# Nine experts by one choice per token: all experts with a mask, or tokens gathered by expert into sixteen slots

**Profiler page.** The page is one execution under the profiler, slowest core; times in us unless marked ns, Lnnn a source line. Parts: engine busy times, 40 slices in busy tenths (PEclk is TensorE's granted clock), DMA queues, the critical chain, the costliest instruction groups (busy, mean ns, idle before and its releaser), DMA issues. The chain is left out here.

```text
span 787.4 us, 20398 instructions
## 1 busy us (share of the span) xinstructions
PE 750.5 (95%) x8258; PEld 585.7 (74%) x8258; DVE 385.9 (49%) x934; ACT 338.2 (43%) x695; POOL 188.1 (24%) x252
## 2 busy tenths in 40 slices
PE   5999999999999999999999999989999998999994
PEld 3777778778877877887787787777877775767673
DVE  5544424342452444244343436766666775543445
ACT  3445444443544444354444445424455445521211
POOL 0001001010010010010000202465767651791004
PEclk9999999999999999999999999999999999999998
DMA  9211110111011011101101113310000022100011
GB/s 330 68 53 55 54 55 8 48 53 53 0 53 53 9 45 53 53 0 53 53 16 37 54 53 107 110 42 3 0 1 2 3 70 82 40 1 0 1 55 54
DMA packets 9472, 37.05 MB, mean 47 GB/s; under 512 B 2633, under 2 KB 2889, under 8 KB 6482
## 3 DMA queue, kind: packets, MB, share of 16 engines
q1 hardware_dynamic: 9426, 36.42, 13.5%
HBM read 34.32 MB, written 2.10 MB: 46 GB/s over the span
## 5 line engine op out<-in xcount | busy, mean ns | idle before, releaser
L95 PE MATMUL pj<-W_hi 128*128 128x512 f32 x512 | 209.3, 409 | 9.8 <-DVE W_lo L595 9.8
L97 PE MATMUL pj<-W_lo,W_hi 128*128 128x512 f32 x512 | 201.2, 393 | 0.0
L96 PE MATMUL pj<-W_hi,W_lo 128*128 128x512 f32 x512 | 200.2, 391 | 0.0
L95 PEld LDWEIGHTS pj<-W_hi 128*128 128x128 f32 x512 | 96.8, 189 | 40.9 <-issue 22.5
L97 PEld LDWEIGHTS pj<-W_lo,W_hi 128*128 128x128 f32 x512 | 96.7, 189 | 21.7
L96 PEld LDWEIGHTS pj<-W_hi,W_lo 128*128 128x128 f32 x512 | 97.1, 190 | 18.0
L236 POOL COPY q_b<-Q_T 128x128 f32 (+1 forms) x32 | 9.3, 291 | 416.5 <-PE tp L359 349.0
L493 ACT ACTIVATE K<-pj,bk 128x512 f32<-128x512 f32 x64 | 44.1, 689 | 136.6 <-PE pj L97 136.6
L655 DVE CUSTOM_DVE_ANT_0 m_flat<-sc,mask 128x257 f32<-128x257 f32 x64 | 25.3, 424 | 115.6 <-PE tp L359 94.3
L508 ACT ACTIVATE p_flat<-m_flat,nmax 128x257 f32<-128x257 f32 x128 | 63.8, 501 | 24.5 <-DVE nmax L655 24.5
L500 ACT ACTIVATE V<-pj 128x512 f32<-128x512 f32 x64 | 38.2, 598 | 73.8 <-PE pj L97 72.5
(11 more groups left out here) (293 smaller groups left out, 1323.1 us busy)
## 6 DMA issues: line engine op xcount, KB each, us to landing
raw<-ctx_dram SPq DMA_DIRECT2D x15, 1024.0 KB, 4.8
raw<-w_dram SPq DMA_DIRECT2D x6, 768.0 KB, 4.4
raw<-w_dram SPq DMA_DIRECT2D x4, 1024.0 KB, 4.8
x_nat<-x_dram SPq DMA_DIRECT2D x2, 1024.0 KB, 11.9
out_dram<-raw SPq DMA_DIRECT2D x8, 256.0 KB, 2.0
raw<-wk_dram SPq DMA_DIRECT2D x2, 512.0 KB, 5.7
p_flat<-ctx_dram SPq DMA_DIRECT2D x2, 512.0 KB, 7.0
m_flat<-wv_dram SPq DMA_DIRECT2D x1, 1024.0 KB, 10.1
```

The source lines that it names most:

```text
L95: eng.matmul(out, a_hi, b_hi, start=first, stop=False)
L96: eng.matmul(out, a_lo, b_hi, start=False, stop=False)
L97: return eng.matmul(out, a_hi, b_lo, start=False, stop=last)
```

**Timings so far.**

- time, median of 3 (lowest to highest): 788.02 us (787.61 to 789.76)
- profiled execution: its own time, its span: 788.92 us, 787.4 us
- TensorE busy (share of the span), matmuls: 750.5 us (95%), 8258
- VectorE busy: 385.9 us (49%)
- ScalarE busy: 338.2 us (43%)
- GpSimd busy: 188.1 us (24%)
- bytes moved by the DMA queues: 37.05 MB, mean 47 GB/s
- granted TensorE clock, mean over the span: 0.991 of full speed

**Computes.**

```python
def _L0_ffn_ref(x, mix_kernel, W1, b1, W2, b2, Wo1, bo1, Wo2, bo2, gamma, beta):
    x_mixed = _mix(x, mix_kernel)               # each token with its two neighbours of the sequence
    h = jnp.einsum('bsd,pdm->bspm', x_mixed, W1) + b1
    stacked_paths = jnp.einsum('bspm,pmd->bspd', h, W2) + b2
    scores = jnp.tanh(x_mixed @ Wo1 + bo1) @ Wo2 + bo2
    idx = jnp.argmax(scores, axis=-1)
    weights = jax.nn.one_hot(idx, P, dtype=stacked_paths.dtype)     # P = 9
    collapsed = jnp.einsum('bspd,bsp->bsd', stacked_paths, weights)
    return _layernorm(x + collapsed, gamma, beta)
...
x = x + _L0_attn_ref(_layernorm(x, axis=-1), ...)
x = x + _L0_ffn_ref(_layernorm(x, axis=-1), ...)
```

**Patch.** The choice of all 1024 tokens is made first. A count by expert gives each token a place in a list in which each expert's tokens begin at a new block of 128; the blocks in use (at most 8 + 9 - 1 = 16) become sixteen slots. Each token's row of 1536 numbers (its mixed row, its normalized row, its x with beta) is stored to device memory, and an indirect DMA on GpSimd gathers the 128 rows of a slot, seven slots deep. A slot is transposed, goes through its one expert with fp32 matmuls (no split into parts), with the weights addressed by a register read from a list, gets its norm, and is scattered to the output by token. Expert weights are loaded whole, in six transfers, and are no longer split. The gate is fp32 too, in four groups of tiles (4, 2, 1, 1). The order of the pieces after the last attention tiles is new, and `idle(5)` puts five matmuls on TensorE whose result nobody reads.

```diff
+        NS = NT + E - 1
+        GROUPS = ((0, 4), (4, 6), (6, 7), (7, 8))
+        PLACED = ((0, 4), (4, 6), (6, 8))
+        rows = nc.dram_tensor("rows", (T, 3 * D), F32).ap()
+        slots = [sq_v[:, :], qk_qT[:, :], xm[:, 0, 0:3 * D], O_flat[:, 0:3 * D], O_flat[:, 3 * D:6 * D],
+                 raw[:, 0, 0:3 * D], raw[:, 1, 0:3 * D]]
+        RING = len(slots)
...
 # GpSimd
+            def gather(k):
+                need(eng, fin, k - RING + 1)
+                eng.indirect_dma_start(slots[k % RING], None, rows,
+                                       bass.IndirectOffsetOnAxis(to_slot[:, k:k + 1], 0)).then_inc(slot_in[k % RING], 16)
...
+            eng.wait_ge(rows_in, 2 * NT * 16)
+            eng.wait_ge(z_stored, (NT + 1) * 16)
+            eng.wait_ge(found_dve, GATHER)
+            for k in range(RING):
+                gather(k)
+            for k in range(NS):
+                make_root(k)
+                if k:
+                    scatter(k - 1)
+                    if k + RING - 1 < NS:
+                        gather(k + RING - 1)
+            scatter(NS - 1)
...
 # TensorE
             def hidden(k):
...
-                for c in range(CT):
-                    mm = three(eng, ph(k)[:, :], w1(0, e, c), w1(1, e, c), xm_hi[:, c, :], xm_lo[:, c, :],
-                               c == 0, c == CT - 1)
+                w_at = eng.value_load(at[0:1, NS + k:NS + k + 1], min_val=0, max_val=2 * 3 * D + 2 * P)
+                eng.wait_ge(xT_out, k + 1)
+                need(eng, h_out, k - 1)
+                eng.matmul(h_bank(k), of_slot[:, k:k + 1].broadcast_to([KB, P]), biases[:, 0:P], start=True, stop=False)
+                for c in range(CT):
+                    mm = eng.matmul(h_bank(k), x_T(k)[:, c * P:(c + 1) * P], w1_all[:, bass.ds(w_at + c * 3 * P, P)],
+                                    start=False, stop=c == CT - 1)
                 mm.then_inc(h_done, 1)
...
-                mm = three(eng, pa[:, t, :], h_hi[slot][:, cols], h_lo[slot][:, cols], w2(0, e), w2(1, e), False, e == E - 1)
...
+            def outputs(k):
+                w_at = eng.value_load(at[0:1, k:k + 1], min_val=0, max_val=(E - 1) * D)
+                eng.wait_ge(hT_out, k + 1)
+                need(eng, mean_made, k - 1)
+                eng.matmul(y_bank(k), of_slot[:, k:k + 1].broadcast_to([KB, P]), biases[:, P:P + D], start=True, stop=False)
+                eng.matmul(y_bank(k), h_T(k), w2_all[:, bass.ds(w_at, D)], start=False, stop=True).then_inc(y_done, 1)
...
+            census()
+            ranks()
+            map_tiles(2)
+            slot_lists()
+            idle(5)
+            x_transposes(0)
             hidden(0)
+            for k in range(1, NS):
+                if k == 1:
+                    x_transposes(1)
+                h_transpose(k - 1)
+                if k + 1 < NS and k > 1:
+                    x_transposes(k + 1)
+                hidden(k)
+                if k == 1:
+                    x_transposes(2)
+                outputs(k - 1)
+            h_transpose(NS - 1)
+            outputs(NS - 1)
...
 # ScalarE
+            for k in range(1, NS):
+                hT_evac(k - 1)
+                if k + 1 < NS and k > 1:
+                    xT_evac(k + 1)
+                h_evac(k)
+                if k == 1:
+                    xT_evac(2)
+                if k > 1:
+                    deviations(k - 2)
...
 # VectorE
+            choose(2)
+            choose(3)
+            find_places(2)
+            find_blocks()
+            mark_places(2)
+            list_blocks()
+            list_tokens()
+            for k in range(NS - 1):
+                residual(k)
+                centre(k)
+                if k:
+                    finish(k - 1)
```

More of the change, by code:

```diff
@@ L86, in build @@
         seen = sem("pe_seen"), sem("dve_seen"), sem("pool_seen")
[L87 to L90, removed]
+        with ExitStack() as attention:
+            W_both = sb("W_both", [P, 2, 5, CT * D], F32R, attention)
+            W_hi, W_lo = W_both[:, 0], W_both[:, 1]
+            cross_attention(nc, io, x_nat, ident, O_T, raw, W_hi, W_lo, bv, bo, o_b, o_first, w_in, whi, wlo, seen)
+        experts = sb("experts", [P, 2, 5, CT * D])
+        self_attention_and_experts(nc, io, out, x_nat, ident, O_T, raw, W_both, experts, bv, bo, o_b, first_pair, w_in, whi, wlo, seen)
 def three(eng, out, a_hi, a_lo, b_hi, b_lo, first, last):
@@ new lines, in slot, with mixed_rows, result, x_T @@
+        def slot(k, part):
+            return slots[k % RING][:, part * D:(part + 1) * D]
+        def mixed_rows(u):
+            return xm[:, u // NH, u % NH * D:(u % NH + 1) * D]
+        def result(k):
+            return xm[:, 1, k % NH * D:(k % NH + 1) * D]
+        def x_T(k):
+            return (e, e_T)[k % 2]
+        def h_rows(k):
+            return z3s[:, k % 2 * P:(k % 2 + 1) * P]
+        def h_T(k):
+            return z3s[:, (2 + k % 2) * P:(3 + k % 2) * P]
+        lists = (pw[0], pt[0], pw[0], pt[0])
@@ new lines, in self_attention_and_experts, with last_bank, rows_bank, xT_bank @@
+        places = (pw[0], pt[0], pw[0])
+        found = pw[0]
+        map_bank, census_bank = pa[:, 2, :], pw[1]
+        def last_bank(c):
+            return pw[1] if c < 2 else pt[1]
+        def rows_bank(u):
+            return pa[:, (0, 1, 3)[u % 3], :]
+        def xT_bank(k):
+            return pt[(k + 1) % 2][:, :]
+        def h_bank(k):
+            return (pw[0][:, 0:P], pa[:, 0, 0:P])[k % 2]
+        def hT_bank(k):
+            return (pw[1][:, 0:P], pa[:, 1, 0:P])[k % 2]
+        def y_bank(k):
+            return pa[:, 2 + k % 2, :]
@@ new lines, in at_rows, with z_rows, x_rows, m_rows @@
+            def at_rows(u, part):
+                return rows[u * P:(u + 1) * P, part * D:(part + 1) * D]
+            def z_rows(u):
+                eng.wait_ge(z3_made, u + 2)
+                eng.dma_start(at_rows(u, 1), z3s[:, :]).then_inc(z_stored, 16)
+            def x_rows(u):
+                eng.wait_ge(xb_made, u + 1)
+                eng.dma_start(at_rows(u, 2), x_nat[:, u, :]).then_inc(rows_in, 16)
+            def m_rows(u):
+                eng.wait_ge(rows_out, u + 1)
+                eng.dma_start(at_rows(u, 0), mixed_rows(u)).then_inc(rows_in, 16)
@@ new lines, in _ @@
+            eng.sem_inc(z_stored, 16)
+            for u in range(5):
+                z_rows(u)
+                if u:
+                    x_rows(u - 1)
+            eng.wait_ge(wo_done, NT)
+            load(0)
+            z_rows(5)
+            eng.wait_ge(qkv_done, 3 * NT - 2)
+            load(1)
+            eng.wait_ge(qkv_done, 3 * NT - 1)
+            load(2)
+            x_rows(4)
+            x_rows(5)
+            eng.wait_ge(x1b_made, NT)
+            eng.dma_start(gamma, row_on_all(io["gamma"])).then_inc(exw_in, 16)
@@ L975, in _ @@
+            z_rows(6)
+            m_rows(0)
+            z_rows(7)
+            for u in range(1, 5):
+                m_rows(u)
+            x_rows(6)
+            x_rows(7)
+            for u in range(5, NT):
+                m_rows(u)
         @block.gpsimd
@@ new lines, in _, with make_root @@
+            mix_end()
+            with_beta(NT - 1)
+            def gather(k):
+                need(eng, fin, k - RING + 1)
+                eng.indirect_dma_start(slots[k % RING], None, rows,
+                                       bass.IndirectOffsetOnAxis(to_slot[:, k:k + 1], 0)).then_inc(slot_in[k % RING], 16)
+            def make_root(k):
+                one = slice(k, k + 1)
+                eng.wait_ge(variance_made, k + 1)
+                eng.tensor_tensor(root[:, one], root_in[:, one], power[:, 0:1], ALU.pow).then_inc(root_made, 1)
@@ L1220, in z3_transposes @@
                 u = it - 3
+                last = isinstance(it, int) and it > NT + 1
                 eng.wait_ge(z3_made, u + 2)
-                if isinstance(it, int) and it > NT:
+                if last:
                     eng.wait_ge(x2_made, NT)
-                    eng.wait_ge(parts_made, 3 * CT * u + 1)
+                    eng.wait_ge(parts_made, 3 * CT * (NT - 1) + 1)
                 else:
@@ L1227, in z3_transposes @@
                 for c in range(CT):
-                    mm = eng.transpose(z3_bank(it)[:, c * P:(c + 1) * P], z3s[:, c * P:(c + 1) * P], ident[:, :])
+                    bank = last_bank(c) if last else pt[1]
+                    mm = eng.transpose(bank[:, c * P:(c + 1) * P], z3s[:, c * P:(c + 1) * P], ident[:, :])
                 mm.then_inc(z3T_done, 1)
@@ L1274, in gate_scores @@
-            def gate_scores(hf):
-                eng.wait_ge(th_made, hf + 1)
-                for t in range(NH):
-                    mm = eng.matmul(pg[hf][:, t * E:(t + 1) * E], th[:, t * P:(t + 1) * P], wo2[:, :], start=True, stop=True)
-                mm.then_inc(gs_done, 1)
-            def choice_transposes(hf):
-                eng.wait_ge(choice_made, hf + 1)
-                for t in range(NH):
```

(208 more changed lines are left out.)

695 lines of the change are left out of this document (292 added, 403 removed).

**Forecast.** TensorE was taken to bound the kernel's end before; transfers and GpSimd would pace the slots after. Last projection near 650 us, 22 us to slots at 672, 64 us to 736, 6 us end: 742 us, range 718 to 768.

**Outcome.** New time over old: 0.9698, so faster.

With the change the kernel takes 765.34 us (median of 4, 762.86 to 766.02); the kernel before, beside it on the same chip, took 788.75 us (median of 4). The ratio is 0.9698 with a 95% interval of 0.9671 to 0.9725: 23 us faster, half of what was forecast.

The account below looks back on a forecast made before the run.

Parts of the forecast that it names:

- the reason: From 640 us to the last matmul near 778 us TensorE sets the time, sending all tokens through all nine experts.
- all four terms of the sum: Last attention projection near 650 us, 22 us to the first slot, 64 us of slots, 6 us end.
- the start of the serial stretch: Last attention projection near 650 us, since three experts' hidden rows no longer stand ahead of it.
- From there to the first slot: Norm, mixing, gate, choice, places, lists and first landing: some thirty short dependent steps, 22 us, slots starting at 672.
- The slots: Sixteen slots at about 4 us, paced by transfers and GpSimd, TensorE 3.0 us each: 64 us, ending at 736.
- The tail: After the slots: last residual, norm and store take 6 us, as the 8 us end does now.
- The strongest way to slower: Gathers land one by one, about 8 us a slot, TensorE at 0.51 clock: 128 us, giving 806 us; slower 0.07.
- What was removed: After 640 us: 432 expert matmuls of 0.40 us (87 us twice); with gate, spreading, biases some 190 us of TensorE work.

**Why the prediction came out as it did.**

The forecast was 742 us (718 to 768) against 788; measured were 765.3 us. The direction and the reason held; the gain was half of the one forecast, 23 us in place of 46, because all four terms of the sum were too small, the first by much.

**Main cause of the gain.** TensorE sends each token through one expert in place of nine, and at the end of this kernel it had been busy nearly all the time. Behind the last self-attention projection, which starts its final add at 660.8 us in both kernels, 126.6 us were left before and 102.3 us after; TensorE was busy for 113 of them before and 79 after. When each expert product of the slots was computed twice, the kernel took 784.1 us, 0.995 of the time before: with TensorE's arithmetic put back to 5.1 us a slot the gain is all but gone, although the splits, masks and spreading that the change took off the other engines were still gone. When only eight of the sixteen slots were computed, it took 733.9 us: a slot costs 3.8 us.

**The step that failed: the start of the serial stretch.** The forecast put the last attention projection near 650 us, because three experts' hidden rows no longer stand ahead of it on TensorE. Its result was taken at 660.86 us, as before (660.78). The trace before shows what these rows could give back. The last tile's softmax was ready at 649.3 us and its weighted sum began behind hidden rows and a spreading product at 651.07; the low part of the sum was ready at 653.7 us and the projection began behind the same at 655.92:

```profile
648.60 0.71 DVE L1675 STREAM_TRANSPOSE e_T<-e 128x512 f32<-128x512 f32 x1
650.76 0.38 PE L1301 MATMUL pw<-choice_b,sel 9*128 9x512 bf16 x1
651.07 1.29 PE L1215 MATMUL pa<-e_T,v 32*32 32x32 f32 x128
653.03 0.69 DVE L1679 TENSOR_TENSOR o_lo<-pa,o_hi 128x512 fp32r<-128x512 f32 x1 [0.47 <-ACT o_hi L1440]
655.92 0.50 PE L95 MATMUL pw<-Wp_hi,o_hi 128*128 128x512 f32 x1
```

That is 1.8 and 2.2 us of waiting, 4 us and not ten. The kernel after has these 4 us, but its scores ended 4.2 us later (648.8 against 644.6 us): they began 1.9 us later, the last of it behind four products of the gate, and TensorE stood for 2.14 us in the middle of them with no releaser in the profile. Here softmax, weighted sum and projection follow at once:

```profile
648.43 0.41 PE L1307 MATMUL pa<-k_T,qk_qT 32*32 32x32 f32 x27 [2.14 <-issue]
652.84 0.71 DVE L1839 STREAM_TRANSPOSE e_T<-e 128x512 f32<-128x512 f32 x1
653.69 1.28 PE L1320 MATMUL pa<-e_T,sq_v 32*32 32x32 f32 x128 [0.26 <-DVE e_T L1839]
656.39 0.50 PE L96 MATMUL pw<-W_both,o_hi 128*128 128x512 f32 x1 [0.21 <-DVE o_lo L1843]
```

In both kernels VectorE took the finished projection late, by 1.8 us before and 1.4 us after, behind work on hidden rows and weight parts before, behind steps of the lists after. With gate, choice and lists left out altogether the projection came at 664.4 us, not earlier. 11 of the 21 us between the forecast and the measured span are this term. What the pause of 2.14 us waits for stays open.

**From there to the first slot: 22 forecast, 24.7 measured.** The forecast had some thirty short dependent steps; the chain has some fifty (VectorE's choice and place steps are 0.15 to 0.25 us each), then 5.3 us from the first gather's issue to TensorE's first transposes. The choice is not what the stretch mostly consists of: with it left out, the last projection and the first gather were still 14.0 us apart in place of 19.4.

**The slots: 64 forecast, 67.6 measured, pace near, with one thing missing.** The forecast said about 4 us a slot, set by transfers and GpSimd's two lists. TensorE alone needs 3.37 us a slot (3.0 were estimated), and so it goes for the third to fifth slot, which had been fetched ahead. From then on a gather waits for its buffer: the slot seven ahead of it must be finished, and GpSimd must have written that slot's scatter list, behind the power of the slot that follows. The chain runs power (0.56), scatter list (1.06), gather list (1.2), landing (7.0 us). In the last fourteen steps, all at full clock, a slot took 3.67 us; with plain stores from another queue in place of the scatters it took 3.37 us there, and the kernel 753.9 us. With three of a slot's four hidden products left out it took 763.4 us: where the clock was full, TensorE then rested a fifth of the time, nearly all of it waiting for gathers. Missing from the sum was the clock: in the profiled execution the first two slots ran at the lower level, 1.2 GHz (0.50 of full from 690 to 698 us, after TensorE had been busy for 1.3 us of each 2 us from 686 to 690). From the first gather's issue to the fifth residual (VectorE's add of an output product) it took 31.3 us, where two other programs that are the same up to there, one with plain stores and one with eight slots, had the full clock from 690 us on and took 27.1 and 26.9 us. What decides which of the two an execution gets is not shown.

The Trainium skill's page "DMA: Bandwidth & Descriptors", section "Anatomy of one DMA — SWDGE (gpsimd) path", puts a DMA issued from GpSimd at about 2.0 us and the bytes at 436 GB/s; for 768 KB that makes an estimate of 3.8 us. This trace has 5.3 us for the first gather and 7.0 us for one in the steady part, with other gathers and scatters in flight; the measurement decides.

**The tail: 6 forecast, 10.0 measured.** The forecast took it from the 8 us behind 780 us in the kernel before; that kernel's last matmul had ended at 777.5 us, 9.9 us before its end. In the kernel after the last residuals are 2.4 us apart, and two powers and three scatter lists follow one another on GpSimd from 753.0 to 758.9 us; with plain stores the same tail took 6.3 us.

**The strongest way to slower, gathers at 8 us a slot and the half clock,** did not come: seven buffers kept several gathers in flight, so with landings of 7 us the later slots took 3.67 us each, 0.30 us over TensorE's own work. The half clock did come for some 8 us, at the first slots.

**What was removed was mis-sized too,** though the sum did not go by it: the forecast counted the 432 expert matmuls at 0.40 us each, 174 us, more than the whole stretch holds. Two split products of the same size, of the projection in the kernel after (timeline: start, us, engine, what):

```profile
656.96 0.40 PE L98 MATMUL pw<-W_both,o_hi 128*128 128x512 f32 x1
657.20 0.39 PE L96 MATMUL pw<-W_both,o_hi 128*128 128x512 f32 x1
```

They are 0.39 and 0.40 us long and start 0.24 us apart; the projection's twelve start 0.23 us apart on average. In sequence 432 of them take about 101 us. The Trainium skill's page "Perfetto Trace Analysis", section "Summary: the profiler window per engine type", says of TensorE that the end of the reported window is an estimate. The starts are what to count by: the 101 us fit into a stretch in which TensorE was busy for 113 us behind the projection, and the 174 us do not.

**What to carry to other kernels.**

Before counting a queue's removed work as an earlier start, read from the trace before how long the next step stood ready behind it (here 1.8 and 2.2 us, not ten), and count what the change puts on the same queue in its place. Price a pipelined engine by the distance between starts, not by durations. Where one engine writes the lists for both gathers and scatters, its small steps and the buffers' depth set the pace together, and a plain store from another queue can be worth more than work taken off TensorE. Before a difference between two profiles is put down to an edit, compare the granted clock of the same stretch in both.

**What the hardware showed beyond that.**

Less work on TensorE twice went with a lower clock. With three hidden products of four left out, stretches of 10 us at full clock with TensorE 79 to 80% busy alternated with stretches at 0.50 to 0.53 (1.2 GHz), and 0.8 us less work a slot gave 0.1 us. Without the choosing, the clock was 0.58 from 640 to 664 us, with TensorE busy for 13 of 24 us, and the projection's matmuls there took 4.9 us in place of 3.1. With each product twice, TensorE never rested from 705 to 771 us and the clock was 1.00.

The clock of one stretch also differed between executions. From 660 to 664 us it was 1.00 in the kernel after, and 0.50 with matmuls added to the first slots and with each product twice, whose programs are the same up to there.

In the unrolled part TensorE stood still with no releaser in the profile, inside bursts of small matmuls (2.14 us in the 128 score products after; 2.54 and 2.34 us in two such bursts without the choosing) and once within the gate (2.63 us); the kernel before has one such pause of 2.56 us, behind its last projection. What they wait for was not tried.

An fp32 product of 128x512 took 1.05 us at full clock, as two entries; three products of split parts of that size take 0.70 us by their starts. So the products that are left became dearer, by half, when their split was dropped.
